# Attention and feed-forward on eight cores: the two normalized forms are transposed by the transfer from DRAM instead of on TensorE

## The edit

Kind 1 and kind 2 lose their transposes on PE, the tile `pX` and ACT's copies. POOL's normalized tile is stored to DRAM as it is (`d_xn1`, with rows permuted, and `d_xn2`), and a whole stripe, 512 rows of 1024 bf16, is read back by one transposing transfer into `xnT` or `x2`. Stripe 0's and stripe 1's loads stand ahead of the slots, that of stripe s + 2 in slot 7 of stripe s. ACT's square roots for tiles 4 to 8 move back among the evictions. The first nine tiles of x have five buffers in place of four, and x tiles 4 to 8 are all requested before stripe 0's V is stored. The loads of 20 gate and up weight tiles, 12 and 8 in a row in stripe 7's slots 0 and 1 before, are spread two a slot from slot 4 of stripe 6 on, and 16 feed-forward tiles instead of 14 are done within the slots, from stripe 7's slot 0 instead of 2.

```diff
@@ -38,8 +38,9 @@
     d_wgu = nc.dram_tensor("d_wgu", [128, 24, 2, 1024], BF16).ap()
     d_wd = nc.dram_tensor("d_wd", [128, 24, 1024], BF16).ap()
     d_x1 = nc.dram_tensor("d_x1", [S_OWN, DM], F32).ap()
-    d_xn2 = nc.dram_tensor("d_xn2", [NT, 128, 1024], BF16).ap()
+    d_xn2 = nc.dram_tensor("d_xn2", [S_OWN, DM], BF16).ap()
+    d_xn1 = nc.dram_tensor("d_xn1", [S_OWN, DM], BF16).ap()
...
@@ -173,10 +167,17 @@
         mk = sb("mk", [128, 2, 128])
+        def x_buf(m):
+            if m < 9:
+                return ((xt[0], None), (xt[1], None), (xr[0], None), (xr[1], None),
+                        (xr[2], None), (xt[0], 0), (xt[1], 1), (xr[0], 2), (xr[1], 3))[m]
+            return xt[(m + 1) % 2], m - 4 if m < 11 else m - 2
...
@@ -192,7 +192,7 @@
             return e_(nc.sbuf_tensor(name, shape, dt))
         wgu = [fb(f"wgu{h}", [128, 2, 1024]) for h in range(20)]
-        x2 = [fb(f"x2s{i}", [128, 4, 1024]) for i in range(2)]
+        x2 = [fb(f"x2s{i}", [128, 8, 512]) for i in range(2)]
...
@@ -259,11 +260,13 @@
-        EARLY = 14
+        EARLY = 16
+        WGU_AT = [(6, 4), (6, 5), (6, 7), (6, 8), (7, 0), (7, 1), (7, 2), (7, 3), (7, 4), (7, 5)]
         def early_at(s, k):
-            n = (s - 7) * 9 + k - 2
+            n = (s - 7) * 9 + k
             return (n % 2, n // 2 * 2) if 0 <= n < EARLY else (None, None)
...
@@ -284,9 +287,8 @@
                         sy.wait_ge(s_pj, 24 * (7 + s))
                     else:
                         sy.wait_ge(s_up, 24 * (s - 1))
-                    for i in range(4):
-                        sy.dma_start(x2[s % 2][:, i], d_xn2[4 * s + i]
-                                     ).then_inc(s_x2[s % 2], 16)
+                    sy.dma_start(x2[s % 2][:], d_xn2[s * 512:(s + 1) * 512, :],
+                                 transpose=True).then_inc(s_x2[s % 2], 16)
...
                 def load_x(m):
-                    if m in (2, 3):
-                        sy.dma_start(xr[m - 2][:],
-                                     x_in[m * 128:(m + 1) * 128, :]).then_inc(s_xf, 16)
-                        return
-                    if m >= 4:
-                        sy.wait_ge(s_xn, ln_no[1, m - 4 if m < 6 else m - 2] + 1)
-                    sy.dma_start(xt[m % 2][:],
-                                 x_in[m * 128:(m + 1) * 128, :]).then_inc(s_xl[m % 2], 16)
+                    buf, before = x_buf(m)
+                    if before is not None:
+                        sy.wait_ge(s_xn, ln_no[1, before] + 1)
+                    sy.dma_start(buf[:], x_in[m * 128:(m + 1) * 128, :]).then_inc(
+                        s_xf[m] if m < 9 else s_xl[(m + 1) % 2], 16)
+                def store_xn1(m):
+                    sy.wait_ge(s_xn, ln_no[1, m] + 1)
+                    s, tt = m // 4, m % 4
+                    rows = d_xn1[s * 512:(s + 1) * 512, :].rearrange(
+                        "(i t w) d -> t i w d", i=8, t=4)[tt]
+                    sy.dma_start(rows, xn[m % 3][:]).then_inc(s_xnst[m % 3], 16)
+                def load_xnT(s):
+                    for i in range(3):
+                        sy.wait_ge(s_xnst[i], 16 * len(range(i, 4 * s + 4, 3)))
+                    if s >= 2:
+                        sy.wait_ge(s_pj, 24 * (s - 1))
+                    sy.dma_start(xnT[s % 2][:], d_xn1[s * 512:(s + 1) * 512, :],
+                                 transpose=True).then_inc(s_xTl[s % 2], 16)
...
                 def store_xn2(m):
-                    sy.wait_ge(s_xTev, ln_no[2, m] + 1)
-                    sy.dma_start(d_xn2[m], xn2s[m % 2][:]).then_inc(s_x2st[m % 2], 16)
+                    sy.wait_ge(s_xn, ln_no[2, m] + 1)
+                    sy.dma_start(d_xn2[m * 128:(m + 1) * 128, :], xn2s[m % 2][:]).then_inc(s_x2st[m % 2], 16)
...
@@ -354,17 +368,27 @@
                         one = bass.AP(mk[:].tensor, mk[:].offset + 64 * 256 + n * 128,
                                       [[256, 8], [0, 64], [1, 128]])
                         sy.dma_start(XT[i][64:72], one).then_inc(s_mask, 16)
+                for m in range(4):
+                    store_xn1(m)
+                load_xnT(0)
                 sy.wait_ge(s_w[3], 16)
-                load_x(4)
-                load_x(5)
+                for m in range(4, 9):
+                    load_x(m)
                 for b in range(4):
                     store_v(0, b)
-                load_x(6)
+                for m in range(4, 8):
+                    store_xn1(m)
+                load_xnT(1)
                 load_v2(0)
-                for m in range(7, 11):
+                store_xn1(8)
+                for m in (9, 10):
                     load_x(m)
                 for s, k in SLOTS:
+                    if k == 7 and s + 2 < 8:
+                        load_xnT(s + 2)
+                    if k in (2, 4, 6, 8) and 4 * (s + 2) + k // 2 < NT:
+                        store_xn1(4 * (s + 2) + k // 2)
                     if k in (1, 2, 3, 4) and s + 1 < 8:
                         store_v(s + 1, k - 1)
...
@@ -381,18 +405,19 @@
                         m = 4 * (s - 1) + (k - 1) // 2
                         if 0 <= m < NT:
                             store_xn2(m)
-                    if (s, k) == (7, 0):
-                        sy.wait_ge(s_pj, 24 * 8)
+                    if (s, k) == (6, 1):
+                        load_x2(0)
                         sy.wait_ge(s_wgu, 16 * 24)
-                        load_x2(0)
-                        for h in range(12):
-                            load_wgu(h)
-                    if (s, k) == (7, 1):
-                        sy.wait_ge(s_S, 2 * 56)
-                        for h in range(12, 20):
-                            load_wgu(h)
+                    if (s, k) in WGU_AT:
+                        h = 2 * WGU_AT.index((s, k))
+                        if h < 12:
+                            sy.wait_ge(s_pj, 24 * 7 + 8 * (h // 4 + 1))
+                        else:
+                            sy.wait_ge(s_S, 2 * 56)
+                        load_wgu(h)
+                        load_wgu(h + 1)
+                    if (s, k) == (7, 7):
                         load_x2(1)
...
             def _(t):
-                def transposes(n, kind, m):
-                    t.wait_ge(s_xn, n + 1)
-                    t.wait_ge(s_xTev, n)
-                    for j in range(8):
-                        mm = t.transpose(pX[:, j, :], xn[n % 3][:, j * 128:(j + 1) * 128],
-                                         ident[:])
-                    mm.then_inc(s_xT, 1)
                 def qkv(q):
                     s, r = q // 24, q % 24
                     src = xnT[s % 2]
                     if q in (0, 4, 8, 12, 16, 20):
                         t.wait_ge(s_w[q // 4], 16)
-                    t.wait_ge(s_xTev, ln_no[1, 4 * s + 3] + 1)
+                    if r == 0:
+                        t.wait_ge(s_xTl[s % 2], 16 * (s // 2 + 1))
                     if q >= 2:
                         t.wait_ge(s_pjev, q - 1)
                     for j in range(8):
...
@@ -524,14 +543,8 @@
                         t.wait_ge(s_silu, i + 1)
                         hidden(i, (pG[0], pU[0])[par], 1, s_up)
-                for m in range(4):
-                    transposes(m, 1, m)
-                for q in range(16):
+                for q in range(24):
                     qkv(q)
-                for i in range(4):
-                    qkv(16 + 2 * i)
-                    qkv(17 + 2 * i)
-                    transposes(4 + i, 1, 4 + i)
                 for s, k in SLOTS:
                     u, v, f = unit_at(s, k), unit_behind(s, k), fc_at(s, k)
                     chunks = list(qkv_at(s, k))
...
@@ -679,20 +674,15 @@
                 for m in range(4):
                     if m < 3:
                         rstd(m + 1)
-                    evict_xT(m, 1, m)
-                for q in range(14):
+                for q in range(16):
                     evict_qkv(q)
                 rstd(4)
-                evict_qkv(14)
                 rstd(5)
-                evict_qkv(15)
-                rstd(6)
                 for i in range(4):
                     evict_qkv(16 + 2 * i)
-                    if i < 2:
-                        rstd(7 + i)
                     evict_qkv(17 + 2 * i)
-                    evict_xT(4 + i, 1, 4 + i)
+                    if i < 3:
+                        rstd(6 + i)
                 for s, k in SLOTS:
                     u = unit_at(s, k)
                     chunks = list(qkv_at(s, k))
...
@@ -850,13 +838,16 @@
                     i = n % 4
                     gp.wait_ge(s_rstd, 2 * n + 2)
                     gp.wait_ge(s_stat, n + 1)
-                    if n >= 3:
-                        gp.wait_ge(s_xT, n - 2)
-                    if kind == 1:
-                        src = xr[m - 2] if m in (2, 3) else xt[m % 2]
-                    else:
-                        src = xr[m % 3]
```

(57 more changed lines are left out.)

## The program it belongs to

```python
# x: (4, 8192, 1024) f32; 16 heads of 64; hidden size 3072; weights int32 times 1/127 in the second half
x = x + attn(layernorm(x))
x = x + ffn(layernorm(x))

def attn(x):                       # attention among the 16 heads of ONE row, no attention along the sequence
    Q, K, V = [(x @ W.T).reshape(b, s, 16, 64) for W in (Wq, Wk, Wv)]
    p = softmax(einsum('bshd,bstd->bsht', Q, K) / 8, axis=-1)
    return einsum('bsht,bstd->bshd', p, V).reshape(b, s, 1024) @ Wfc.T

def ffn(x):
    return (silu(x @ wg.T) * (x @ wu.T)) @ wd.T
```

## Where the time went without the edit

| what | value |
|---|---|
| time, median of 3 runs | 1658.0 us (1657.79 to 1661.99) |
| the profiled execution's own time; its span on the slowest core | 1662.13 us; 1660.6 us |
| PE, ACT, DVE busy | 95%, 35%, 35% |
| 0 to 83 us: PE busy; granted clock 0 to 41, 41 to 83; DMA | 40 us; 1.00, 0.75; 181 GB/s |
| 260 to 500 us: PE busy; granted clock | 240 us; 1.00 |
| 580 to 700 us: PE busy; granted clock 580 to 640, 640 to 700 | 98.5 us; 0.96, 0.92 |
| 920 to 1660 us: PE busy; granted clock | 735 us; 1.00 |
| slots of stripe 0 begin; first down matmul of the second part | 103.08 us; 743.11 us |
| chain that ended last, by engine | PE 88%, DMA 5%, SP's queue 4% |

### Profiler output for the unedited kernel

How to read it: one execution, slowest core, us unless ns; L and a number is a source line. 1 busy time by engine, 2 the same in 40 slices (tenths; PEclk the granted TensorE clock), 3 DMA queues, 4 the chain that set the end, 5 groups by cost and what they waited for, 6 DMA issues and landing times.

```text
span 1660.6 us, 27326 instructions; the slowest of 8 cores (1648.8 to 1660.6 us)
## 1 busy us (share of the span) xinstructions
PE 1575.1 (95%) x9216; PEld 762.7 (46%) x9216; DVE 581.9 (35%) x1411; ACT 584.2 (35%) x1740; POOL 107.6 (6%) x127
## 2 busy tenths in 40 slices
PE   5489999999999986899999999999999999999998
PEld 2145555555554543444444444444444444444443
DVE  1137676776775674411211111111111111111111
ACT  3268787787886774410110110110110110110110
POOL 3001111111211110000000000000000000000000
PEclk9789999999999998999999999999999999999999
DMA  9937979777685687252102102102102102102001
GB/s 180 182 83 155 175 160 204 163 180 162 174 196 110 158 228 242 100 218 88 39 1 89 39 1 89 39 1 89 39 1 89 39 1 89 38 1 89 14 1 51
DMA packets 121734, 165.87 MB, mean 100 GB/s; under 512 B 73728, under 2 KB 81920, under 8 KB 119808
## 3 DMA queue, kind: packets, MB, share of 16 engines
q1 hardware_dynamic: 106368, 136.86, 28.5%
q0 software_dynamic: 15232, 27.27, 11.6%
HBM read 140.51 MB, written 69.21 MB: 126 GB/s over the span
## 4 chain that ended last, share of the span: by engine, by line
PE 88%; DMA 5%; SPq 4%; ACT 1%; issue 1%; DVE 0%; POOL 0%; ACTq 0%; DVEq 0%; POOLq 0%
PE pD L591 20%; PE pG L509 20%; PE pU L509 19%; PE pJ L457 17%; PE pF L499 6%; DMA WkS<-WkT 2%; SPq L337 2%; PE pT L476 2%; PE pS L467 1%; PE pX L436 1%; DMA d_V<-Vn 1%; SPq L273 1%; PE pO L486 1%; DMA xr<-x 1%; SPq L288 0%
## 5 line engine op out<-in xcount | busy, mean ns | idle before, releaser
L674 ACT ACTIVATE sg<-pG 128x512 bf16<-128x512 f32 x185 | 110.5, 597 | 802.5 <-PE pG L509 802.4
L509 PE MATMUL pG<-x2s,wgu 128*128 128x512 bf16 x1536 | 365.2, 381 | 11.9 <-ACT sg L674 10.9
L509 PE MATMUL pU<-x2s,wgu 128*128 128x512 bf16 x1536 | 363.8, 380 | 0.0
L591 PE MATMUL pD<-wds,hT 128*128 128x512 bf16 x1536 | 332.8, 379 | 0.0
L799 DVE SCALAR_TENSOR_TENSOR hT<-pU,sg 128x512 bf16<-128x512 f32 x185 | 127.8, 691 | 497.2 <-PE pU L509 497.2
L509 PEld LDWEIGHTS pG<-x2s,wgu 128*128 128x128 bf16 x1536 | 150.1, 98 | 193.3 <-issue 15.9
L591 PEld LDWEIGHTS pD<-wds,hT 128*128 128x128 bf16 x1536 | 150.3, 98 | 181.2
L509 PEld LDWEIGHTS pU<-x2s,wgu 128*128 128x128 bf16 x1536 | 150.3, 98 | 180.3 <-issue 1.8
L660 ACT ACTIVATE A<-pS,nmx 128x128 bf16<-128x128 f32 x512 | 180.0, 379 | 39.2 <-DVE nmx L746 38.4
L457 PE MATMUL pJ<-xnT,WqS 128*128 128x512 bf16 x512 | 123.7, 386 | 28.3 <-ACT QT L648 27.7
L842 DVE SCALAR_TENSOR_TENSOR yt<-pD,yt 128x512 f32<-128x512 f32 x64 | 44.2, 691 | 287.3 <-PE pD L591 287.3
(11 more groups left out here) (46 smaller groups left out, 839.8 us busy)
## 6 DMA issues: line engine op xcount, KB each, us to landing
xr<-x SPq DMA_DIRECT2D x34, 512.0 KB, 6.2
d_x<-xr SPq DMA_DIRECT2D x32, 512.0 KB, 8.2
yt<-d_x SPq DMA_DIRECT2D x32, 512.0 KB, 3.2
y<-yt SPq DMA_DIRECT2D x32, 512.0 KB, 4.1
xt<-x SPq DMA_DIRECT2D x30, 512.0 KB, 6.8
d_wgu<-wgu POOLq DMA_DIRECT2D x24, 512.0 KB, 9.6
wgu<-d_wgu SPq DMA_DIRECT2D x24, 512.0 KB, 16.8
V<-d_V SPq DMA_DIRECT2D x8, 1024.0 KB, 9.5
```

What stands on the lines that cost most here:

```text
L509: mm = t.matmul(bank[:], wgu[h][:, part, j * 128:(j + 1) * 128], x[:, :, j * 128:(j + 1) * 128], start=(j == 0), stop=(j == 7))
L591: mm = t.matmul(pD[n % 4][:], hT[k][:, tb * 128:(tb + 1) * 128], wds[k // 4][:, k % 4, half * 512:(half + 1) * 512], start=(k == 0), stop= ...
L674: a.activation(sg[i % 2][:], bank[:], AF.Silu, bias=0.0, scale=DEQ).then_inc(s_silu, 1)
```

## Expected

PE's own work was taken to bound the slots and the feed-forward part. Sum: 1658 - 26 - 4 + 7 - 14 + 8 = 1629 us; predicted 1628, 8 in 10 between 1600 and 1672.

## On the chip

The kernel now needs 2.5% more time.

The changed kernel takes 1700.3 us (median of 4 runs, 1698.1 to 1705.8) against 1658.6 us: a ratio of 1.0252, interval 1.0222 to 1.0282, slower by 41.7 us. The forecast was 1628, so it failed on direction and size.

A forecast was written before the change was run, and what follows sets the result against it.

The forecast's parts named there:

- net 7 us lost: Start: early x loads remove a 24.1 us wait, but four stores and a transposing load precede the first projection; 7 us lost.
- 8 us of new stalls: Added first-norm traffic, 8 MB stored and 8 MB loaded, with all 16 stripe loads transposing: 8 us allowed.
- stripe 1's form: Start: stripe 1's transposed first-norm data, behind the V stores, at 100 to 115 us against a first slot at 103.
- 26 us of removed work: Slots where PE is full: some 48 of the 64 removed transpose groups, 0.54 us each, save 26 us.
- 30 us of it: Removed transposes taken as time: 26 us where PE is full, 4 us in the hand-over.
- The hand-over: Between slots and feed-forward part: spreading weight loads removes a 9.2 us queue wait; some 14 us gained with other effects.
- the rival: Transposing 1 MB load takes 20 us or more of the whole DMA: near 1690 us; slower overall given 0.18.

## Looking back

### Why the prediction was wrong

The main cause of the measured loss is the first norm's round trip through DRAM. With the first norm transposed on PE again, all else as changed, the second norm's round trip included, the kernel took 1598 us, 103 below the changed kernel's 1700. Between the profiled executions of these two kernels, 98 us apart, the loss has two places: the first slot begins 57 us later (130.1 against 72.9 us), and the six stripes of slots behind it (slot 0 of stripe 0 to slot 0 of stripe 6) take 40 us longer (455.9 against 415.7). The prediction had the two places as "net 7 us lost" at the start and "8 us of new stalls" for the rest; these two terms are the steps that failed.

**The start, the larger part, was under-sized.** The prediction put the first projection at 40 to 50 us, stripe 1's form at 100 to 115 and the net loss at 7; measured were 76.5, 129.8 and 27. The step that failed is the cost of a round trip while the weights are being loaded: the first store took 21.2 us and the load 23.1, where at 117 us transfers of the same kind take 4.0 and 8.4, and POOL's fourth tile waited 28.9 us for a buffer that the first store held. The loss is in truth larger than 27, since the other parts of the change bring the first slot from 103 down to 73 us when no round trip stands ahead of it. Putting only the first eight tiles back on PE brought the first slot 58 us forward and gave 46 us (1700 to 1654); the slots then took 13 us longer, which stays unexplained. The prediction also had stripe 1's form wait behind V's stores. Those were issued by 95 us; what it waited for was POOL, whose tile 4 lacked only ACT's square root, and ACT took that behind its evictions, at 107.9 us. PE waited 9.1 us for this form. That moving these square roots forward would save the wait was not tried.

**The slots were nearly left out of the sum.** The prediction gave 8 us of new stalls for 16 MB of added traffic, seen as a matter of DMA load (share 0.84), beside 26 us of removed work. The six stripes of slots became 39 us longer, not 18 shorter: in them PE waited 28 us for V's evictions and 20 us for the transposed form, where the kernel before had waited 3 and 2. The first norm's tile store, which waits for POOL, had been put ahead of V's store in the same slot of the one in-order queue. V's buffers came free late, PE waited, and the granted clock over 130 to 640 us was 0.94, where it had been 0.99. With only that order turned round (V's store first, same transfers, same start) the kernel took 1659 us, 41 less; in the six stripes the waits for V fell to 5 us and those for the form to 13, although the DMA share there rose from 0.84 to 0.91, and they took 418.5 us, 3 more than with the first norm on PE. This is shown. So in the slots nearly all of the loss was order, and what the reordered kernel still loses against that one (1659 against 1598 us) is the start, 54 of 61 us. The description of the kernel before says that an early wait in this queue holds up all behind it; the prediction used it only for the start.

**Removed work: right for the second norm, not seen for the first.** Taking the second norm's 32 groups of transposes away gave 15 us; 28 of them lie within attention's slots, and at 0.54 us they would make 15.1. For all 64 groups PE's busy time fell from 1575 to 1540 us in the reordered kernel, 35 us, and 64 times 0.54 is 34.6; so the size of the work was read rightly. But the prediction took 30 us of it as time. The first norm's 24 groups in the slots, 13 us, shortened nothing, even in the reordered kernel: it took 418.5 us for the six stripes where the kernel that still does them took 415.7, since PE still waited for V and for the form.

**The hand-over and the free parts: right, and under-sized.** The prediction gave 14 us to the hand-over; from stripe 6's first slot to the first down matmul it went from 223.6 to 193.9 us, 30 less. And with both norms on PE, the early x loads, the spread weight loads and the two more feed-forward tiles took the kernel to 1613 us, 46 below 1659: the 24 us for which PE had stood still at the start did go, for good. The change is thus a good part of 46 us, a small one of 15, and one that costs 103.

**The transposing load: the rival had the right sign.** The prediction's way to a slower kernel was a transposing load of 20 us or more, with waits of 10 us seven times and 20 more at the start, near 1690 us. The load took 8 to 10 us as a rule and 23 at the start, and in the slots PE waited for the form twice, 20 us in all; that 1690 lies near the measured 1700 is partly luck, since V's waits were not in it. With plain loads of the same bytes, which leave the data untransposed, the kernel took 1670 us, 31 less than changed, but still 11 more than before, so this alone does not explain the loss. With plain loads in pieces of 256 bytes it took 1691. Of the 31 us, 15 lie ahead of the first slot and 13 in the six stripes, where the waits for the form fell from 20 to 4 us and those for V did not fall. So this is for the most part another loss than the queue's order, which acted on V's waits and left the start as it was. What the reordered kernel would gain from plain loads was not tried; it still waited 13 us for the form in its slots, and its start was as late.

The Trainium skill says in Advanced Engine Details and Errata, section X-Bar Transpose (TRN2), that "TRN2 transpose DMAs are as fast as regular DMAs". The traces here agree only for a regular load of as many packets. For the second norm's loads (`x2`), most of them in the quiet feed-forward part, the median 1 MB transposing load landed 8.3 us after its issue, a plain one in pieces of 256 bytes 8.7, and a plain one in large pieces 5.6; the issue itself held the queue for 5.8, 0.63 and 0.32 us.

### What to carry to other kernels

In a queue that issues in order, put the transfers that free a buffer on the busy engine's path ahead of those that wait for a slow producer: turning that order round in each slot was worth 41 us here, with not one byte less. A round trip through DRAM is cheap where its consumer is far away (15 us won with the second norm) and dear at a start, where the first matmul waits for it while the weights fill the DMA (57 us later here). And time the parts of a bundle apart: this one held 46 us of gain that the total hid.

### What the runs showed of the hardware

A transposing load of 512 rows by 1024 bf16 is moved as 4096 packets of 256 bytes: the packets under 512 bytes went from 73,728 to 139,520, by 65,792, and 16 loads of 4096 are 65,536 (256 are left over). 1 MB in 4096 packets is 256 bytes each. The Trainium skill's DMA: Bandwidth & Descriptors, in its Specifications, sets 512 bytes as the least transfer for line rate; that agrees with the two plain forms, 22 us apart for the same bytes in 256-byte and in larger pieces.

Its issue is not free either, in the changed kernel:

```profile
L324 SPq DMA_TRANSPOSE xnT<-d_xn x8: 4880/6218/21006, 53.2 to 572.3; - x8
...
DMA to landing us min/median/max: 7.5/9.8/23.1
```

(min/median/max ns of the issue, first and last start, then the landing.) The issue of the first norm's loads took 4.9 us at the least and 21.0 with the DMA full, and nothing behind it in the queue is issued for so long. The plain load of small pieces at the start returned from its own issue in 0.68 us, and the issue of the next transfer then took 19.0.
